# A five-stage block on one core: first tile ahead of the weight splits, coefficients in row order, the mean in mid-tile, and another output stage

### What is the reference?

```python
x = x + 0.5 * ffn(layernorm(x));  x = x + attn(layernorm(x));  x = x + 0.5 * ffn(layernorm(x))

def ffn(x):                       # x_prev: x one token earlier, zero at a sequence's start
    xr = mu_r * x + (1 - mu_r) * x_prev;  xk = mu_k * x + (1 - mu_k) * x_prev
    return sigmoid(xr @ W_r.T) * (square(relu(xk @ W_k.T)) @ W_v.T)

def attn(x):                      # 16 heads of 32 features
    q, k, v = (silu(causal_conv4(x @ W + b)) for each)      # q and k divided by their norm per head
    alpha, beta = sigmoid(x @ Wa + ba), sigmoid(x @ Wb + bb)
    gate = silu(x @ Wg + bg)
    for t in tokens:              # S: a 32x32 state per sequence and head
        S = alpha*S + beta * outer(v - alpha * (S @ k), k);  o[t] = S @ q
    y = normalise(o over tokens and the head's features) * gn_scale + gn_bias
    return (gate * y) @ Wo + bo
```

### What does the change do?

- ffn and ain: x of the first tile is loaded first, each weight has its own semaphores, the splits are spread over VectorE, ScalarE and GpSimd and placed between the steps of the first tile's layer norm; `sums(1)` comes earlier.
- ain: `mean(t + 1)` moves from the tile's start to after its second product, `sums(t + 2)` from behind `convolve(t, 10)` to behind `decays(t)`; the root of the head sums goes ahead of `silu(t, 10)`; the selection matrix is built by VectorE.
- `coeffs` has a new order, so that each kind is stored by one transfer per tile instead of four, and loaded per chunk by 5 early and 5 late transfers instead of 9 and 5. The rows of a chunk's load are 512 bytes; they were 512, 1024 and 1536.
- rec: loads of the first chunk come first; GpSimd waits for the masks, the state and the end decays later.
- aout: gating on GpSimd, all steps by feature tile (128x512) instead of by whole tile, 7 banks instead of 4, six x buffers of 128x512 instead of one of 128x2048, statistics two sequences ahead, no loops.

The core of the diff:

```diff
 # ffn, VectorE
-            for n, stage in zip("rkv", (mix["r"], mix["k"], act2)):
-                split_weight(nc, dve, stage[:], W[n][0][:], W[n][1][:], count)
...
+            sums(0)
+            weight_high("r")
+            centre(0)
+            weight_low("r")
+            weight_high("k")
+            weight_low("k")
             dve.wait_ge(ident_step, 2)
-            sums(0)
-            centre(0)
             deviations(0)
+            sums(1)
             normalise(0)
             differ(0)
...
 # ain, SyncE
-            def store_rows(t, k, tile, row):
-
-                for g in range(KT):
-                    rows = slice(row + g * HG, row + (g + 1) * HG)
-                    sp.dma_start(coeffs[bass.ds(t * CPT, CPT), :, k, g, :].rearrange("c h i -> h c i"),
-                                 tile[rows, :].rearrange("h (c i) -> h c i", i=CH)).then_inc(coeff_stored, 16)
+            def store_rows(pair, s, k, tile, row):
+
+                sp.dma_start(coeffs[bass.ds(pair, 1), s % 2 * CPT:(s % 2 + 1) * CPT, k, s // 2, :, :].rearrange("a c r i -> r (a c) i"),
+                             tile[row:row + H, :].rearrange("r (c i) -> r c i", i=CH)).then_inc(coeff_stored, 16)
 # ain, VectorE
                 decays(t)
+                if ahead == 2:
+                    sums(t + 2)
                 convolve(t, 6)
...
                 convolve(t, 10)
-                if ahead == 2:
-                    sums(t + 2)
                 norms(t)
 # ain, ScalarE
-                silu(t, 10, more)
                 act.wait_ge(heads_summed, 8 * t + 8)
                 nc.scalar.activation(inv_norm[HROWS, :], ps_rows[HROWS, :], ACT.Sqrt).then_inc(rooted, 1)
+                silu(t, 10, more)
 # ain, TensorE
             def slot(t, s, more):
-                if more:
-                    mean(t + 1)
                 pe.wait_ge(x_low, t + 1)
...
+                    if more and u == 1:
+                        mean(t + 1)
...
-                    if more and u == 10:
+                    if more and u == 11:
                         spread_rstd(t + 1)
 # rec, SyncE
             def load_early(p, c, s):
                 for h in range(HG):
-                    rows = slice(h * HD, (h + 1) * HD)
-                    sp.dma_start(decay[s][rows].rearrange("p b g i -> p b (g i)"),
-                                 coeff_rows(h, p, c, K_DECAY, 1)).then_inc(early_loaded[s], 16)
-                    sp.dma_start(early[s][rows, :, 0:3].rearrange("p b k g i -> p b (k g i)"),
-                                 coeff_rows(h, p, c, K_BETA, 3)).then_inc(early_loaded[s], 16)
+                    sp.dma_start(early[s][h * HD:(h + 1) * HD].rearrange("p k b g i -> p (k b) (g i)"),
+                                 coeff_rows(h, p, c, K_DECAY, 4)).then_inc(early_loaded[s], 16)
...
 # rec, GpSimd
-            pool.wait_ge(masks_loaded, 16)
-            pool.wait_ge(state_zero, 1)
-            pool.wait_ge(end_loaded, 16 * HG)
             for m in range(3):
                 scale(m, m % 2, m // 2 + 1)
+                if m == 0:
+                    pool.wait_ge(masks_loaded, 16)
...
+            pool.wait_ge(state_zero, 1)
+            pool.wait_ge(end_loaded, 16 * HG)
 # aout, VectorE: the loop over the tiles
+            for t in range(NT):
+                b, s = divmod(t, TPB)
                 for m in range(KT):
...
+                    if t + 1 < NT:
+                        split_low(t + 1, m)
+                    if b + 2 < B and s == 0:
+                        partial(b + 2, m)
+                        if m == KT - 1:
+                            aggregate(b + 2)
+                    if b + 2 < B and s == 1 and m == 2:
+                        head_variance(b + 2)
+                    if b + 2 < B and s == 1 and m == 3:
+                        head_scale(b + 2)
+                    finish(t, m)
 # aout, GpSimd
+            for t in range(1, NT):
+                pool.wait_ge(gate_loaded[t % 2], 16 * (t // 2 + 1))
+                for g in range(KT):
+                    pool.wait_ge(normed, KT * t + g + 1)
...
+                    nc.gpsimd.tensor_tensor(o_view, gate[t % 2][:, g, :], o_view, ALU.mult).then_inc(gated, 1)
 # aout, TensorE
-            def project(t, s):
-                pe.wait_ge(low_ready, t + 1)
-                pe.wait_ge(added, KT * t)
+            def project(t, m):
+                n = KT * t + m
+                if n >= RING:
+                    pe.wait_ge(added, n - RING + 1)
+                product(nc, ring[n % RING][:], w_hi, w_lo, m, high[t % 2], low[t % 2]).then_inc(projected, 1)
```

More of the change, by code:

```diff
@@ L106, in ffn_phase @@
         v_used, out_ready = sem("v_used"), sem("out_ready")
+        stage = {"r": mix["r"], "k": mix["k"], "v": act2}
         block = ctx.enter_context(nc.Block())
@@ L111, in _ @@
         def _(sp):
-            for n, stage in zip("rkv", (mix["r"], mix["k"], act2)):
-                sp.dma_start(stage[:], w_dram[n]).then_inc(w_loaded, 16)
-            sp.dma_start(mu[:], mu_dram).then_inc(w_loaded, 16)
             sp.dma_start(x[:], src[0, :, :, :]).then_inc(x_loaded, 16)
+            for n in "rkv":
+                sp.dma_start(stage[n][:], w_dram[n]).then_inc(w_loaded[n], 16)
+            sp.dma_start(mu[:], mu_dram).then_inc(mu_loaded, 16)
             def load_x(t):
@@ L146, in _, with weight_high, weight_low @@
             dve.wait_ge(dve_step, 2)
-            dve.wait_ge(w_loaded, 16 * 4)
-            count = [w_split, 0]
-            for n, stage in zip("rkv", (mix["r"], mix["k"], act2)):
-                split_weight(nc, dve, stage[:], W[n][0][:], W[n][1][:], count)
-            dve.wait_ge(w_split, count[1])
-            nc.vector.memset(var_tok[:], 0.0).then_inc(consts, 1)
+            def weight_high(n):
+                dve.wait_ge(w_loaded[n], 16)
+                nc.vector.tensor_copy(W[n][0][:], stage[n][:]).then_inc(w_high[n], 1)
+            def weight_low(n):
+                dve.wait_ge(w_high[n], 1)
+                nc.vector.tensor_tensor(W[n][1][:], stage[n][:], W[n][0][:].bitcast(F32), ALU.subtract).then_inc(w_split[n], 1)
             def sums(t):
@@ L240, in _ @@
             mixes(0, "k", 1)
-            sums(1)
             with dve.Fori(0, NT - 2) as t:
@@ L317, in slot, with weight_high @@
                     high(t + 1, "k", 1)
-            act.wait_ge(consts, 1)
+            def weight_high(n):
+                act.wait_ge(w_loaded[n], 16)
+                nc.scalar.activation(W[n][0][:], stage[n][:], ACT.Copy).then_inc(w_high[n], 1)
             square(0)
+            weight_high("v")
             deviation(0)
@@ L475, in _ @@
         def _(sp):
[L476 to L480, removed]
+            sp.dma_start(x[:], src[0, :, :, :]).then_inc(x_loaded, 16)
+            sp.dma_start(stage["q"], w_dram["q"]).then_inc(w_loaded["q"], 16)
+            sp.dma_start(wab_in[:], wab_dram).then_inc(ab_loaded, 16)
+            sp.wait_ge(padded_w, 1)
             for n in range(2):
@@ L483, in _ @@
                     rows = slice((2 + 2 * n + r) * H, (3 + 2 * n + r) * H)
-                    sp.dma_start(xc[:, :, rows], wab_dram[:, :, n * H:(n + 1) * H]).then_inc(w_loaded, 16)
-                    sp.dma_start(ab_bias[rows, :], ab_bias_dram[n * H:(n + 1) * H, :]).then_inc(w_loaded, 16)
-            sp.dma_start(x[:], src[0, :, :, :]).then_inc(x_loaded, 16)
+                    sp.dma_start(ab_bias[rows, :], ab_bias_dram[n * H:(n + 1) * H, :].rearrange("(g h) o -> h g o", h=HG),
+                                 allow_slow_non_contiguous=True).then_inc(ab_loaded, 16)
+            for n in "kvg":
+                sp.dma_start(stage[n], w_dram[n]).then_inc(w_loaded[n], 16)
+            for dst, s in ((bias[:], bias_dram), (taps[:], conv_dram)):
+                sp.dma_start(dst, s).then_inc(bias_loaded, 16)
             def load_x(t):
@@ L551, in _, with weight_high @@
[L551 to L556, removed]
+            dve.wait_ge(mask_ready, 2)
+            def weight_high(n):
+                dve.wait_ge(w_loaded[n], 16)
+                nc.vector.tensor_copy(W[n][0][:], stage[n]).then_inc(w_high[n], 1)
@@ new lines, in weight_low, with select_heads @@
+            def weight_low(n):
+                dve.wait_ge(w_high[n], 1)
+                nc.vector.tensor_tensor(W[n][1][:], stage[n], W[n][0][:].bitcast(F32), ALU.subtract).then_inc(w_split[n], 1)
+            def select_heads():
+                for n in range(2 * KT):
+                    for h in range(HG):
+                        col = (2 + n // KT) * H + h * KT + n % KT
+                        last = nc.vector.memset(head_sum[h * HD:(h + 1) * HD, n, col:col + 1], 1.0)
+                last.then_inc(heads_selected, 1)
@@ new lines, in place_ab @@
+            def place_ab():
+                dve.wait_ge(ab_loaded, 16 * 5)
+                for n in range(2):
+                    for r in range(2):
+                        cols = slice((2 + 2 * n + r) * H, (3 + 2 * n + r) * H)
```

(175 more changed lines are left out.)

259 lines of the change are left out of this document (132 added, 127 removed).

### Where does the old version spend its time?

The page is one execution under the profiler, slowest core; times in us unless marked ns, Lnnn a source line. Parts: engine busy times, 40 slices in busy tenths (PEclk is TensorE's granted clock), DMA queues, the critical chain, the costliest instruction groups (busy, mean ns, idle before and its releaser), DMA issues. The chain is left out here.

```text
span 3776.9 us, 196383 instructions
## 1 busy us (share of the span) xinstructions
PE 3342.2 (88%) x83728; PEld 2789.8 (74%) x83728; DVE 2768.5 (73%) x4434; ACT 1571.1 (42%) x2280; POOL 1762.8 (47%) x1664
## 2 busy tenths in 40 slices
PE   4999996799999999994999999999995764999999
PEld 3888885576767666663999999999994552888887
DVE  5676674677878787873888888888886664667665
ACT  2545542576767677670111111111112321544544
POOL 0332322456565555553777777777770000232332
PEclk9999998899999999997999999999997886999999
DMA  2212213132323232224666666666664443121221
GB/s 78 100 69 98 100 67 113 45 94 80 93 80 93 80 93 80 82 70 140 186 186 188 189 187 186 187 188 188 187 188 151 187 179 134 67 100 67 100 94 62
DMA packets 389849, 458.30 MB, mean 121 GB/s; under 512 B 65072, under 2 KB 365616, under 8 KB 365872
## 3 DMA queue, kind: packets, MB, share of 16 engines
q1 hardware_dynamic: 389808, 457.79, 38.1%
HBM read 337.03 MB, written 120.60 MB: 121 GB/s over the span
## 5 line engine op out<-in xcount | busy, mean ns | idle before, releaser
L262 POOL TENSOR_TENSOR ffn_out<-ffn_gate,ffn_xres 128x512 f32<-128x512 f32 x128 | 221.3, 1761 | 791.0 <-DVE ffn_gate L229 790.6
L604 DVE SCALAR_TENSOR_TENSOR ain_conv<-ain_padded,ain_taps,ain_conv 128x512 f32<-128x512 f32 x384 | 430.7, 1122 | 13.6
L1223 ACT ACTIVATE rec_yf<-rec_ps_f 128x256 f32<-128x256 f32 x129 | 49.6, 384 | 633.2 <-DVE rec_f_t L1154 633.2
L708 POOL TENSOR_TENSOR ain_conv<-ain_conv,ain_term 128x512 f32<-128x512 f32 x192 | 281.8, 1468 | 16.0
L1038 POOL TENSOR_TENSOR rec_d_norm<-rec_dmat,rec_early 128x512 f32<-128x512 f32 x131 | 166.9, 1274 | 202.0 <-DVE rec_dmat L1104 202.0
L1263 PE MATMUL rec_ps_scores<-rec_qk_pe,rec_kb 32*32 32x64 f32 x8320 | 143.8, 216 | 88.3 <-issue 45.8
L46 PE MATMUL ffn_ring<-ffn_mixkh,ffn_wkh 128*128 128x512 f32 x512 | 216.2, 422 | 0.0
L46 PE MATMUL ffn_ring<-ffn_mixrh,ffn_wrh 128*128 128x512 f32 x512 | 215.7, 421 | 0.0
L759 ACT ACTIVATE ain_buf<-ain_conv 128x512 f32<-128x512 f32 x192 | 121.0, 630 | 224.7 <-POOL ain_conv L708 127.2
L1263 PEld LDWEIGHTS rec_ps_scores<-rec_qk_pe,rec_kb 32*32 32x32 f32 x8320 | 126.6, 105 | 105.6 <-issue 105.6
L46 PE MATMUL ffn_ring<-ffn_act_h,ffn_wvh 128*128 128x512 f32 x512 | 201.7, 394 | 0.0
(11 more groups left out here) (239 smaller groups left out, 10284.0 us busy)
## 6 DMA issues: line engine op xcount, KB each, us to landing
rec_early<-coeffs SPq DMA_DIRECT2D x532, 96.0 KB, 2.3
rec_late<-streams SPq DMA_DIRECT2D x130, 384.0 KB, 3.4
streams<-ain_buf SPq DMA_DIRECT2D x48, 1024.0 KB, 5.1
rec_qk_pe<-streams SPq DMA_DIRECT2D x131, 256.0 KB, 3.1
rec_late<-coeffs SPq DMA_DIRECT2D x520, 64.0 KB, 2.2
rec_decay<-coeffs SPq DMA_DIRECT2D x532, 32.0 KB, 2.3
rec_early<-streams SPq DMA_DIRECT2D x133, 128.0 KB, 2.2
ffn_x<-in_x SPq DMA_DIRECT2D x16, 1024.0 KB, 8.4
```

The source lines that it names most:

```text
L262: last = nc.gpsimd.tensor_tensor(out[:, m, :], gate[:, m, :], xres[:, m, :], ALU.add)
L604: nc.vector.scalar_tensor_tensor(out=out[:], in0=pad[:, n:n + TOK], scalar=taps[:, u // KT, u % KT, n:n + 1], in1=out[:], op0=ALU.mult, op ...
L708: nc.gpsimd.tensor_tensor(out[:], out[:], term[:], ALU.add).then_inc(pool_conv, 1)
L1223: nc.scalar.activation(yf[:, 1], ps_f[:, :, 1, :], ACT.Copy).then_inc(f2_ready, 1)
```

### What were the times without the change?

| | |
|---|---|
| time, median of 3 runs | 3779.1 us (3776.89 to 3781.73) |
| profiled execution | 3778.79 us, span 3776.9 us |
| TensorE matmul (PE) busy | 3342.2 us, 88% of the span |
| VectorE (DVE) busy | 2768.5 us, 73% |
| GpSimd (POOL) busy | 1762.8 us, 47% |
| ScalarE (ACT) busy | 1571.1 us, 42% |
| DMA | 458.30 MB, 389849 packets, mean 121 GB/s |
| granted TensorE clock, mean | 0.955 |

### What was predicted before the run?

TensorE is nearly full in two of five stages, so gains come only where it idles; 80 + 45 + 25 + 10 + 40 + 15 = 215 us, cut by 5 for overlaps, gives 3569 us, 8 in 10 between 3535 and 3625.

### What happened to the run time?

Faster: a run takes 4.2% less time than it did.

The kernel after takes 3619.24 us (median of 4 runs, 3617.27 to 3620.39), the kernel before 3778.84 us (4 runs). The ratio is 0.9577, with a 95% interval of 0.956 to 0.9593: 159.6 us less. The forecast was 3569 us, so the direction and the range held, and the size was 50 us too hopeful.

The account below looks back on a forecast made before the run.

Parts of the forecast that it names:

- Output stage: Attention output stage: about 11.5 us a tile at full clock, limited by TensorE, with a shorter head; minus 80 us.
- Tiles of the attention input stage: Attention input tiles: earlier sums and the mean in mid-tile remove most of 58 us of TensorE waits; minus 45 us.
- Heads of the feed-forward stages: Both feed-forward heads: x first and earlier sums of the second tile save 20 us each; minus 40 us.
- head of the attention input stage: Attention input head: loading x first instead of last takes off about 25 us.
- Drain of the attention input stage: Attention input, after the last tile: row-order stores, a quarter as many, shorten the drain; minus 10 us.
- Recurrence: Recurrence start: first scores waited 42.4 us for GpSimd, itself waiting for loads needed later; minus 15 us, loop unchanged.
- The fear that smaller pieces in the coefficient loads would slow the recurrence: Recurrence loop: 512-byte pieces raise DMA share to about 0.97, adding 240 us, kernel about 3810 us; slower 0.04.

### Why the forecast had the direction, and where its size failed

The main cause of the 159.6 us is that TensorE stands idle less, 302.3 us of the span instead of 434.7. That is 132 of the 158 us by which the two profiled spans differ; the other 26 us are a shorter busy time for the same 83728 matmuls, 3316.4 us instead of 3342.2, at a mean granted clock of 0.972 instead of 0.955. With the rewritten output stage alone the kernel before took 55.6 us less; with the new order of loads and splits in the two feed-forward stages alone, 37.9 us less; and in the attention input stage, 63.3 us shorter in the traces, putting the mean back at the tile's start gave back 22.3 us of it, while 21.7 us are its shorter head.

The forecast was 210 us less, the sum of six terms. Every term came out smaller than forecast, 158 us in all in the traces instead of 215, and the time lies 6 us inside the upper end of the range (3535 to 3625).

- Output stage, forecast 80 us, measured 53.9. This is the step that failed most: a tile was to take 11.5 us, limited by TensorE, because VectorE's work came to 9.5 us. The work was counted well (148.57 us of VectorE in 16 tiles, 9.3 each), and from the third tile to the seventh the tiles did come 11.2 us apart. But the sum of an engine's work is not its place in a chain. TensorE stood still for 13.4 us ahead of the second tile, since VectorE waited for a matmul that stood behind the whole first tile in TensorE's program; with that matmul behind the tile's second product the wait fell to 7.9 us, and the stage took 2.6 us less. From the seventh tile on they came 13.4 us apart, since VectorE waited for x and GpSimd for gates that SyncE, itself waiting for its stores, asked for late; with the gate loads issued by ScalarE they came 12.7 us apart and the kernel took 14.9 us less. The forecast that the clock would be full was also too high: it was 0.94. The head, to which the sum gave next to nothing (16 tiles of 11.5 us instead of 265 us are 81 us by themselves), gave 7.5 of the 53.9 us: 21.1 us to the first product instead of 28.6.
- Tiles of the attention input stage, forecast 45 us, measured 33.7. The waits for the mean did go, 58 us without the head, but 50.0 us of waits for ScalarE's squares came up in their place. With the reader of these squares moved one product later the kernel took 10.3 us more, and the waits moved on to two other places: by the waits, the tile is now paced by the chain over ScalarE, GpSimd and VectorE. The forecast counted the wait away and never asked which chain would end last next. By idle time alone it would have missed by far more, 12.2 us instead of 45. The other 21.4 us came from a term that the forecast did not have, and that is luck: TensorE's busy time for the same matmuls fell from 944.6 to 923.1 us, as the granted clock rose from 0.97 to 1.00. In the kernel before, TensorE stood still in one piece at a tile's start, 3.64 us in the tile shown here, and the clock was low behind it:

```profile
1194.80:1198.40 3.60, 0.04 (x1) 0.00 (x0) 3.56 (x3) 2.06 (x3) 3.31 (x3) 0.97 0.00 0
1198.40:1202.00 3.60, 3.52 (x7) 2.18 (x8) 3.12 (x3) 3.13 (x5) 3.13 (x3) 0.56 0.00 0
1202.00:1206.00 4.00, 4.00 (x19) 3.23 (x18) 3.81 (x5) 2.92 (x4) 0.00 (x0) 1.00 0.59 173
```

The columns are the stretch, its length, the busy times of TensorE (matmuls, then weight loads), VectorE, ScalarE and GpSimd, the granted clock, the DMA share and GB/s. In the kernel after, the waits inside the tiles are 1.7 us at most. With the mean back at the tile's start the clock of the tiles fell to 0.98 and the busy time rose by 15.1 us.

- Heads of the feed-forward stages, forecast 40 us, measured 34.6; head of the attention input stage, forecast 25, measured 21.7. The mechanism was as told, x first and splits in the gaps. What is missing stands in VectorE's instructions beside GpSimd's low parts: a diagonal of 0.69 us took 4.48 in one feed-forward head and 4.35 in the other, and in the attention input head the low part of the k weight took 6.58 us, where that of the q weight took 2.28. The forecast had put GpSimd's share of the splits at no cost. No run took the splits off GpSimd, so this reading rests on the traces, and how much of the missing time it accounts for stays open.
- Drain of the attention input stage, forecast 10 us, measured 7.9.
- Recurrence, forecast 15 us, measured 6.3. The first scores did come 15.5 us earlier in the stage (6.4 us after its first load, 21.9 before), but that was the wrong milestone: the first turned state, with which the loop gets going, came only 6.8 us earlier. In the timeline of the kernel after, VectorE waits for the masks, which now lie behind the first chunk's loads:

```profile
1643.80 1.93 PE L1327 MATMUL rec_ps_scores<-rec_qk_pe,rec_kb 32*32 32x64 f32 x64 [19.28 <-DMA rec_qk_pe<-streams]
1647.27 0.69 DVE L1168 TENSOR_TENSOR_SCAN rec_dmat<-rec_early,rec_masks 128x256 f32<-128x256 f32 x1 [8.64 <-DMA rec_masks<-in_masks]
```

Between the first scores and the instruction that needs both them and the masks it is 7.0 us, where it was 2.6: 4.4 of the 8.7 us that were lost. The others lie behind that, 1.9 of them a wait for the second chunk's load; no run put the masks first.

- The fear that smaller pieces in the coefficient loads would slow the recurrence did not come true: the DMA share of the loop was 0.66 after 0.65, and the loop took 1083.7 us from the first turned state to the last, after 1082.1.

### What carries over to other kernels?

When a wait is taken out of a loop, look for the chain that ends next, at its real places in each engine's program: here 58 us of waits became 50 us of others. Ask too what one long wait of TensorE costs behind it: here, with the mean back at the tile's start, the same matmuls took 15.1 us longer, at a clock of 0.98 instead of 1.00. A queue that waits for its own stores before it asks for more holds back everything behind it in its program, whatever buffers are free; give prefetches to an engine that has no such wait. In a stage's head, load what the first tile needs first, and ask of work given to GpSimd which VectorE instructions run beside it: here one grew from 0.69 to 4.48 us.

### What did the runs show of the hardware?

The stretched VectorE instructions end about their own length after GpSimd's: the diagonal that took 4.48 us began at 3024.47 and ended at 3028.95, 0.55 us after GpSimd's subtraction of 128x2048 (3021.73, 6.67 us) had ended, and alone it takes 0.69 us. The low part of the k weight in the attention input head, 2.3 us alone, ended 2.15 us after a GpSimd subtraction (637.75, 4.95 us). The Trainium skill, "SBUF — State Buffer", section "SBUF: two separate sides", says that VectorE with two inputs in SBUF and a GpSimd instruction that reads SBUF share one pair of ports, held by whichever starts first for its whole instruction, while the other blocks. The trace agrees with that order in both places, though GpSimd's spans in it are rough.

A load of coefficients in the recurrence, 128 KB in rows of 512 bytes, lands in 2.8 us; before, 96 KB in rows of 1536 bytes landed in 2.3. The stretch of the loop moves 207 MB in 324674 packets, where it was 204 MB in 230141, at 186 GB/s after 185, and its DMA share is 0.66 after 0.65: here the share followed the bytes and not the number of pieces.

TensorE's granted clock, in the kernel before, was 0.56 of full speed from 1198.4 to 1202.0 us, after TensorE had stood still for 3.64 us; it has two levels, 1.2 and 2.4 GHz, so most of that stretch was at the lower one. From 1202.0 us it was 1.00. In the tiles of the attention input stage of the kernel after, with 44 waits of 1.7 us at most, it was 1.00 over the stretch. Not every wait of about this length was followed by a low clock: in the output stage of the kernel after, TensorE waited 3.09 us at 2892 us, and the clock was 1.00 from 2860 to 2950 us.
